# Vision tower on one core: values stored in DRAM by head class with a ones column, and loaded as diagonal blocks without a mask product

### Which function is being tuned?

```python
h = _L0_tok_ref(x, g1, b1, W_mlp, b_mlp, g2, b2)          # norm, 768 -> 256, norm
h = _layernorm(h + _L0_attn_ref(h, w_qkv, w_o, log_xi))
h = _layernorm(h + _L0_ffn_ref(h, gate_w, ...))
...
# in _L0_attn_ref: the part that the change touches
scores = jnp.einsum('bhqd,bhkd->bhqk', q, k) * dh ** (-0.5) + bias[None]
attn = jax.nn.softmax(scores, axis=-1)
out = jnp.einsum('bhqk,bhkd->bhqd', attn, v)
```

### What was edited?

Values go to DRAM as 18 slots of 17 (306 values a row): heads sorted by their number modulo 3, each followed by a one; two slots are spare. One transfer for each of the three classes writes the class's 6 slots of 17 (408 bytes) straight into its 36 partitions of `vbd`, whose other blocks were set to zero at the start. `mask_v`, its mask and the tile `vrep` are gone, and `attend` waits for the transfers. The load of a pair is issued four steps later in the SP program than before, since it now writes a buffer that `attend` reads. ScalarE copies the values of a tile in two instructions in place of one, and GpSimd sets `vs` and `vbd` at the start of the program. The weights of v are permuted on the way in.

```diff
+VROW = TRI * GROUPS * VW
+FIRST = 2 * GROUPS - 1
+V_ORDER = [h for c in range(TRI) for h in range(c, HEADS, TRI)]
...
-    v_dram = nc.dram_tensor("v_rows", (TOK, D), F32).ap()
+    v_dram = nc.dram_tensor("v_rows", (TOK, VROW), F32).ap()
...
-        vrep, _n = carve(_n, [PAIRS, 2, D], "r i d")
-        vbd, _n = carve(_n, [PAIRS, 2, HEADS, VW], "r i h w")
-        tmp, _n = carve(_n, [4, CT], "n t")
-        assert _n <= SHARED_W
+        vbd, _n = carve(SHARED_W - 2 * PAIRS * VROW, [PAIRS, 2, TRI, GROUPS, VW], "r i c g w")
+        tmp, _n = carve(0, [4, CT], "n t")
+        assert _n <= A_SLOTS * PATCH
...
             def load_v(t, n, u):
-                wait(sp, S["v_masked"], t - PAIRS + 1)
+                wait(sp, S["pv_mm"], t - PAIRS + 1)
                 for c in range(TRI):
-                    sp.dma_start(vrep[c * SEQ:(c + 1) * SEQ, u % PAIRS, :, :],
-                                 part_of(v_dram, t, 2 * SEQ).rearrange("(i k) d -> k i d", k=SEQ)).then_inc(vrep_in[u % PAIRS], 16)
+                    sp.dma_start(vbd[c * SEQ:(c + 1) * SEQ, u % PAIRS, :, c, :, :].rearrange("p i g w -> p i (g w)"),
+                                 part_of(v_dram, t, 2 * SEQ)[:, c * GROUPS * VW:(c + 1) * GROUPS * VW]
+                                 .rearrange("(i k) d -> k i d", k=SEQ)).then_inc(v_in[u % PAIRS], 16)
...
-            walk_pairs(sp, [(load_v, 0), (store_last, SETUP + 3), (set_pads, 0)])
+            walk_pairs(sp, [(load_v, SETUP), (store_last, SETUP + 3), (set_pads, 0)])
...
+            pool.memset(vs, 1.0).then_inc(S["v_ones"], 1)
+            pool.memset(vbd, 0.0).then_inc(S["v_zero"], 1)
...
-            def mask_v(t, n, u):
-                r = u % PAIRS
-                pool.wait_ge(vrep_in[r], 16 * TRI * (2 * n + u // PAIRS + 1))
-                wait(pool, S["pv_mm"], t - PAIRS + 1)
-                if isinstance(t, int) and t == 0:
-                    pool.tensor_copy(vbd[0:TRI * SEQ, :, :, :, DH].rearrange("p r i h -> p (r i) h"),
-                                     v_mask.rearrange("p (a h) -> p a h", a=1).to_broadcast([TRI * SEQ, CI, HEADS]))
-                for i in range(2):
-                    last = pool.tensor_tensor(
-                        vbd[0:TRI * SEQ, r, i, :, 0:DH], vrep[0:TRI * SEQ, r, i, :].rearrange("p (h d) -> p h d", h=HEADS),
-                        v_mask.rearrange("p (h a) -> p h a", a=1).to_broadcast([TRI * SEQ, HEADS, DH]), ALU.mult)
-                last.then_inc(S["v_masked"], 1)
...
-            walk_pairs(pool, [(shift, SETUP), (mask_v, SETUP)], tail)
+            walk_pairs(pool, [(shift, SETUP)], tail)
...
-                act.activation(vs[:, u, :], banks[6][:, 0:D], ACT.Copy).then_inc(S["v_out"], 1)
+                if isinstance(t, int) and t == 0:
+                    act.wait_ge(S["v_ones"], 1)
+                heads = banks[6][:, 0:D].rearrange("p (h d) -> p h d", h=HEADS)
+                act.activation(vs[:, u, 0:FIRST, 0:DH], heads[:, 0:FIRST, :], ACT.Copy)
+                act.activation(vs[:, u, FIRST + 1:HEADS + 1, 0:DH], heads[:, FIRST:, :], ACT.Copy).then_inc(S["v_out"], 1)
                 act.wait_ge(S["v_out"], t + 1)
-                act.dma_start(rows_of(v_dram, t), vs[:, u, :]).then_inc(v_stored[u], 16)
+                act.dma_start(rows_of(v_dram, t), vs[:, u, :, :].rearrange("p s w -> p (s w)")).then_inc(v_stored[u], 16)
...
-                pe.wait_ge(S["v_masked"], t + 1)
+                pe.wait_ge(v_in[u % PAIRS], 16 * TRI * (2 * n + u // PAIRS + 1))
...
-                                         vbd[0:k, u % PAIRS, i, g * TRI:g * TRI + heads, :].rearrange("p h w -> p (h w)"),
+                                         vbd[0:k, u % PAIRS, i, 0:heads, g, :],
...
-        "w_q": chunks(w_q), "w_k": chunks(w_k), "w_qs": chunks(w_qs), "w_ks": chunks(w_ks), "w_v": chunks(w_v),
+        "w_q": chunks(w_q), "w_k": chunks(w_k), "w_qs": chunks(w_qs), "w_ks": chunks(w_ks), "w_v": chunks(w_v.reshape(D, HEADS, DH)[:, V_ORDER].reshape(D, D)),
```

More of the change, by code:

```diff
@@ L72 @@
 _n = 0
-for _name, _w in (("ident", P), ("k_heads", PACK), ("v_heads", HEADS), ("cos", SEQ), ("sin", SEQ),
+for _name, _w in (("ident", P), ("k_heads", PACK), ("cos", SEQ), ("sin", SEQ),
                   ("causal", SEQ), ("dist", SEQ), ("decays", HEADS), ("experts", EXPERTS), ("groups", NGROUP),
@@ L205, in program @@
                  "h_sum h_stats h_var h_rstd h_normed h_scaled h_ready h_turned hT_out v_mm v_out "
-                 "qk_mm k_mul q_mul k_rot q_rot kexp_out q_out v_masked p_zero "
+                 "qk_mm k_mul q_mul k_rot q_rot kexp_out q_out v_ones v_zero p_zero "
                  "scores_mm biased maxed shifted exped p_turned pT_out pv_mm sum_inv attended "
@@ L217, in program @@
         x_in, xT_in, h_stored, v_stored = ([sem(f"{n}{u}") for u in range(A_SLOTS)] for n in ("x_in", "xT_in", "h_stored", "v_stored"))
-        vrep_in, a_stored = [sem(f"vrep_in{r}") for r in range(PAIRS)], [sem(f"a_stored{u}") for u in range(4)]
+        v_in, a_stored = [sem(f"v_in{r}") for r in range(PAIRS)], [sem(f"a_stored{u}") for u in range(4)]
         a_in, h_in = ([sem(f"{n}{u}") for u in range(2)] for n in ("a_in", "h_in"))
@@ L241, in program @@
         hs, _n = carve(_n, [A_SLOTS, D], "u n")
-        vs, _n = carve(_n, [A_SLOTS, D], "u n")
+        vs, _n = carve(_n, [A_SLOTS, TRI * GROUPS, VW], "u s w")
         hTs, _n = carve(_n, [A_SLOTS, DC, P], "u c n")
-        assert _n <= SHARED_W
+        assert _n <= SHARED_W - 2 * PAIRS * VROW
         kexp0, _n = carve(2 * PACK * CT, [2, PACK, CT], "a h t")
-        vrep, _n = carve(_n, [PAIRS, 2, D], "r i d")
-        vbd, _n = carve(_n, [PAIRS, 2, HEADS, VW], "r i h w")
-        tmp, _n = carve(_n, [4, CT], "n t")
-        assert _n <= SHARED_W
+        vbd, _n = carve(SHARED_W - 2 * PAIRS * VROW, [PAIRS, 2, TRI, GROUPS, VW], "r i c g w")
+        tmp, _n = carve(0, [4, CT], "n t")
+        assert _n <= A_SLOTS * PATCH
         sc = sb("sc", [P, 2, HEADS, SEQ])
@@ L366, in _ @@
             sp.wait_ge(S["zeros_set"], 1)
+            sp.wait_ge(S["v_zero"], 1)
             pads = sent.rearrange("(b m) n -> b m n", m=P)
@@ L493, in _ @@
             tail = walk(pool, TILES, [(power("x_var", "x_rstd", ve, rs, A_SLOTS), 0), (power("h_var", "h_rstd", ve2, rs2, A_SLOTS), 1), (h_affine, 2)], A_SLOTS, hold=True)
-            v_mask = const["v_heads"][0:TRI * SEQ, :]
-            pool.wait_ge(S["consts_in"], 16)
-            def mask_v(t, n, u):
-                r = u % PAIRS
-                pool.wait_ge(vrep_in[r], 16 * TRI * (2 * n + u // PAIRS + 1))
-                wait(pool, S["pv_mm"], t - PAIRS + 1)
-                if isinstance(t, int) and t == 0:
-                    pool.tensor_copy(vbd[0:TRI * SEQ, :, :, :, DH].rearrange("p r i h -> p (r i) h"),
-                                     v_mask.rearrange("p (a h) -> p a h", a=1).to_broadcast([TRI * SEQ, CI, HEADS]))
-                for i in range(2):
-                    last = pool.tensor_tensor(
-                        vbd[0:TRI * SEQ, r, i, :, 0:DH], vrep[0:TRI * SEQ, r, i, :].rearrange("p (h d) -> p h d", h=HEADS),
-                        v_mask.rearrange("p (h a) -> p h a", a=1).to_broadcast([TRI * SEQ, HEADS, DH]), ALU.mult)
-                last.then_inc(S["v_masked"], 1)
             def shift(t, n, u):
@@ L1317, in shape_constants @@
     put("k_heads", p // DH % PACK == np.arange(PACK)[None])
-    put("v_heads", (p < TRI * SEQ) & (np.arange(HEADS)[None] % TRI == p // SEQ))
     pos = np.arange(SEQ, dtype=np.float32)
```

### Where does the old version spend its time?

One profiled execution on the slowest core, in us unless ns is written; L12 is line 12 of the kernel. 1 busy time (PEld: TensorE's weight loads), 2 busy tenths in 40 slices (PEclk: granted clock), 3 DMA queues, 4 the chain that ended last, 5 costly groups with the idle time before them and its releaser, 6 DMA issues.

```text
span 776.7 us, 18234 instructions
## 1 busy us (share of the span) xinstructions
PE 644.0 (83%) x4372; PEld 530.3 (68%) x4373; DVE 448.5 (58%) x1611; ACT 303.1 (39%) x634; POOL 419.7 (54%) x495
## 2 busy tenths in 40 slices
PE   5777789999987786766733999999999999996585
PEld 4666666777775675655612878878888888885463
DVE  3744437888864887887742454544554455554474
ACT  0112145566553767666401333333333333332022
POOL 2445536666670477777770454555555555556121
PEclk9999999999996889999756999999999999999698
DMA  7666627565552334342232567676666665553795
GB/s 257 212 211 210 208 70 194 158 150 145 143 135 90 89 124 138 121 132 99 98 107 76 169 208 235 185 242 188 215 210 214 203 183 159 166 156 110 282 370 207
DMA packets 85817, 133.36 MB, mean 172 GB/s; under 512 B 13585, under 2 KB 65041, under 8 KB 85777
## 3 DMA queue, kind: packets, MB, share of 16 engines
q1 hardware_dynamic: 67152, 91.32, 40.1%
q0 software_dynamic: 13440, 36.83, 12.8%
q10 hardware_dynamic: 5184, 4.72, 1.8%
HBM read 134.21 MB, written 54.83 MB: 243 GB/s over the span
## 4 chain that ended last, share of the span: by engine, by line
PE 26%; issue 26%; SPq 17%; POOL 15%; DVE 6%; DMA 6%; ACT 3%; POOLq 0%; DVEq 0%; ACTq 0%
PE bank L1271 7%; SPq L432 6%; SPq L424 5%; POOL shared L507 5%; SPq L103 4%; PE bank L1215 4%; PE bank L1287 3%; POOL dispatched_rows L527 3%; POOL rs L478 3%; DMA shared<-patches 3%; POOL sc L515 2%; PE bank L1081 2%; PE bank L1249 2%; ACT dsp L645 2%; DMA xe<-dispatched_rows 2%
## 5 line engine op out<-in xcount | busy, mean ns | idle before, releaser
L537 POOL DMA_INDIRECT expert_rows<-shared,ids x172 | 164.9, 959 | 147.0 <-DVE shared L1040 116.2
L1271 PE MATMUL bank<-shared,pr 128*128 x688 | 163.6, 381 | 0.0
L1271 PEld LDWEIGHTS bank<-shared,pr 128*128 128x128 f32 x688 | 124.7, 191 | 13.6
L1030 DVE TENSOR_SCALAR kept_ids<-xe,lowest,cst 128x1 uint32<-128x1 uint32 x172 | 39.1, 269 | 158.9 <-ACT pr L660 158.9
L527 POOL DMA_INDIRECT dispatched_rows<-dsp,desti x108 | 106.3, 984 | 32.6 <-issue 31.7
L478 POOL TENSOR_TENSOR rs<-ve,minus_half 128x1 f32<-128x1 f32 x72 | 42.3, 588 | 124.8 <-DVE ve L727 123.1
L654 ACT ACTIVATE pr<-bank 128x512 f32<-128x512 f32 x86 | 51.3, 597 | 107.8 <-PE bank L1249 107.7
L1287 PE MATMUL bank<-shared,pr 128*128 x344 | 88.4, 380 | 0.0
L660 ACT ACTIVATE pr<-bank 128x256 f32<-128x256 f32 x86 | 33.0, 383 | 99.2 <-PE bank L1271 99.2
L1249 PE MATMUL bank<-cst,xe 128*128 128x128 f32 x344 | 53.5, 279 | 18.2 <-DMA xe<-dispatched_rows 17.8
L1249 PEld LDWEIGHTS bank<-cst,xe 128*128 128x128 f32 x344 | 42.1, 143 | 31.7 <-issue 14.7
(11 more groups left out here) (168 smaller groups left out, 1192.4 us busy)
## 6 DMA issues: line engine op xcount, KB each, us to landing
shared<-w_moe SPq DMA_DIRECT2D x172, 384.0 KB
xe<-dispatched_rows SPq DMA_DIRECT2D x172, 129.0 KB
shared<-expert_rows SPq DMA_DIRECT2D x18, 768.0 KB, 6.4
dispatched_rows<-xe SPq DMA_DIRECT2D x65, 129.0 KB, 3.0
shared<-patches_t SPq DMA_DIRECT2D x18, 384.0 KB, 3.5
shared<-patches SPq DMA_DIRECT2D x18, 384.0 KB, 4.1
shared<-v_rows SPq DMA_DIRECT2D x96, 72.0 KB
expert_rows<-shared,ids POOLq DMA_INDIRECT x172
```

The lines of the kernel that those rows point to most:

```text
L537: pool.indirect_dma_start(ys, bass.IndirectOffsetOnAxis(ap=ids2[:, u, i:i + 1], axis=0), ye[:, u, i, :], None).then_inc(y_sent[u], 16)
L1271: last = pe.matmul(banks[2 + u % 2][:, i * 2 * INTER:(i + 1) * 2 * INTER], xeT[:, u % 2, i, c, :], w[:, c * 2 * INTER:(c + 1) * 2 * INTER] ...
```

### How long did it take before?

| what | value |
|---|---|
| time, median of 3 runs | 776.63 us (773.25 to 777.06) |
| the profiled execution, its own time and its span | 778.56 us, span 776.7 us |
| busy in the span: PE, DVE, POOL, ACT | 83%, 58%, 54%, 39% |
| first stage, 0 to about 115 us | in 0 to 80 us: PE busy 58.61, POOL 33.60, ACT 12.57 |
| attention, 120 to 160 us | PE 38.97, DVE 34.03, POOL 26.21, ACT 23.55, DMA share 0.65 |
| attention, 160 to 200 us | PE 39.82, DVE 32.99, POOL 26.89, ACT 22.91, DMA share 0.58 |
| POOL memset of 2592 values a partition, at the start | 2.26 us |
| loads of `v_rows` before, a pair | 3 issues on the SP queue, 1.2 to 1.5 us |

### What was expected?

The prediction took TensorE to bound the attention stage. Its terms, -1.4 - 0.5 + 0.2, gave about -1.7 us from 776.63 us; it predicted 775.0 us, range 771.0 to 778.5.

### Did it help?

Change in run time: +0.87%.

The changed kernel is slower: 784.02 us (median of 10 runs, 781.3 to 788.31) against 777.12 us for the kernel before in the same comparison (773.25 to 781.5). The ratio is 1.0087, with a 95% interval of 1.0064 to 1.011. The profiled execution took 785.1 us.

A forecast was written before the change was run, and what follows sets the result against it.

The forecast's parts named there:

- What bounds the stage: Attention stage, about 116 to 232 us: TensorE binds, busy 39.82 of 40 us from 160 to 200 us.
- The mask product removed: Attention stage: only eight short steps without a projection gain, 0.18 us of TensorE idle time each, 1.4 us in all.
- the first pairs: First pairs of the attention stage, where TensorE still waits: another 0.5 us gained.
- The step that failed: Loads of values in the attention stage: they start after the pair four back is attended, still some 10 us ahead of use.
- The strongest way to the other side: Attention stage: later loads of 408-byte pieces queue behind pads, `attend` waits 0.3 us in 32 pairs, 786 us; slower: chance 0.10.
- What was added at the start: Program start: memsets of 3366 values a partition fit into the 14.04 us in which GpSimd is idle.
- The second copy: ScalarE, each tile: only the last one delays the attention stage, by about half of the single copy's 0.38 us.

### Why was the prediction wrong?

The prediction said 1.7 us faster, and the kernel became 6.9 us slower, 784.02 against 777.12 us.

The main cause: the queue of SyncE (the SP queue), which issues all transfers of the attention stage, needs at least as much time for a pair of images as TensorE does, and the change took away the distance that had hidden this. A pair has seven issues: three loads of values, two stores of attended rows, and two pads, transfers of 129 KB that set to zero rows of `dispatched_rows` to which tokens are sent later. These seven took 3.70 us before and 3.91 us after, and 3.89 and 4.09 us in the mean of fourteen steps of the loop, against 3.7 us of TensorE for a pair with its share of the projections and 2.3 us in the last pairs, which have none. With the two pads of a pair joined in one transfer, so one issue less and the same bytes, the changed kernel came down from 784.02 to 774.93 us, and the attention stage from 124.84 to 118.08 us (118.74 before the change).

- **What bounds the stage.** The prediction said TensorE, from distances of 4.12 and 2.55 us between groups of score products with next to no idle time. That was right for the kernel before in the middle of the stage, but it looked at compute engines alone. The SP queue is not counted as busy on the page, and it was just as full: with the two pads of a pair in one transfer, the kernel before itself gained 0.49% (ratio 0.9951).
- **The mask product removed.** The prediction did not believe the 5% that the chain put on the mask product, and gave its removal 1.4 us and the first pairs 0.5 us. The first part was right: GpSimd's idle time ahead of the shift rose by 43.1 us as 41.7 us of products went. The size was too large still: with the pads moved out of the stage in both versions, the stages are 116.50 us with the mask product and 116.07 us without it, a difference that one profile each can't tell from nothing.
- **The step that failed.** The prediction said that the loads, which now start only when the pair four back has been attended, come "still some 10 us ahead of use". The figure itself held at the start of the loop, where a load was issued at 163.82 us for an `attend` at 173.49 us, 9.7 us ahead (22.1 us before the change). What failed is the "still": it left out the time that the issuing queue needs. A load stands in line with stores and pads, and the distance was down to 4.1 us twelve pairs later and to 2.7 us at the last: that load was issued at 237.89 us, for a product that began at 240.59 us. TensorE waited 7.3 us ahead of `attend` in five places, and the stage grew by 6.1 us.
- **The issues that got dearer.** Not foreseen at all: each class of heads has its own column offset, and in the loop it is added to a register ahead of the second and the third load. The three loads went from 1.24 to 1.44 us. With the offset left out, and so with wrong values for two of the three classes, the kernel took 779.12 us and the stage 121.00 us, 3.8 us less. Some 2.4 to 3 us of this are the offset's, 0.16 to 0.2 us in each of 15 steps; another 1.2 us is that two single issues in the last steps happened to be shorter.
- **The strongest way to the other side.** The prediction named later loads of 408-byte pieces that queue behind the pads, put it at 0.3 us in each of 32 pairs, 786 us, and gave a slower kernel a chance of 0.10. The queueing was right and the size close. The pieces were not the reason, since their number and the bytes stayed the same when joined pads took the loss away. The Trainium skill's page "DMA: Bandwidth & Descriptors", section Specifications, puts line rate at pieces of 512 bytes and more; the packets under that size rose here from 13585 to 20496, and no run shows a cost of it. Nor was each pair late: the waits came in five places, from 219 us on, where TensorE's steps are short.
- **What was added at the start.** The memsets fit into GpSimd's idle time, as forecast: it still had 11.67 us idle ahead of its first real work at 18.53 us. The second copy took 0.23 us and the first 0.32 us, against 0.38 us for the single one. The first score products began at 115.82 us before and at 117.03 us after, but kernels with the same first stage as the changed one began them anywhere from 113.51 to 117.77 us, so that 1.2 us can't be put on the change.

The rows of the first work of GpSimd in the changed kernel, and of the first of its two copies:

```profile
18.53 0.56 POOL L484 TENSOR_TENSOR rs<-ve,minus_half 128x1 f32<-128x1 f32 x1 [11.67 <-DVE ve L721]
```

```profile
114.57 0.32 ACT L559 ACTIVATE shared<-bank 128x176 f32<-128x176 f32 x1 [1.14 <-PE bank L1091]
```

Putting the load back to its old place in the SP program, four steps earlier, does not help: with it the changed kernel took 789.58 us. The buffer that the load fills is now read by `attend` itself, four pairs long, so an early load only blocks the stores behind it, and VectorE waited 25.4 us for those. Before the change the masked copy was a second set of four buffers between the load and `attend`, and this is what the change gave up with the product.

What stays open: why a few issues take 0.6 to 1.9 us in place of 0.4, and how much of the 6.1 us is theirs; they stand in every profile, in those without a loss too. And with the mask product or without it, the kernels with relieved queues can't be told apart in total time.

### What carries over to other kernels?

Count the issues of a DMA queue for each step of a loop as you count an engine's work, and set the sum beside the engine that binds: the page does not show a queue as busy. Do this for the shortest steps too, here the last pairs. A copy between a load and its use is also a buffer, and taking it away shortens the distance over which late transfers stay unseen, here from 22.1 to 9.7 us. When such a change loses, first save issues (two transfers into one, no offset that a register must carry) before you look at bytes.

### What did the runs show of the hardware?

An issue on the SP queue cost more in a loop than in unrolled code. In the unrolled part of the changed kernel a step of seven issues took 3.02 us (150.14 - 147.12), 0.43 us each; in the loop it took 3.91 us (221.06 - 217.15), 0.56 us each, with register moves and additions between the issues. The unrolled step, from the SP queue of the changed kernel:

```profile
147.12 1.27 SPq L382 DMA_DIRECT2D shared<-v_rows  x3
148.44 0.78 SPq L389 DMA_DIRECT2D attended_rows<-ao  x2
149.26 0.84 SPq L377 DMA_DIRECT2D dispatched_rows<-xe  x2
150.14 1.27 SPq L382 DMA_DIRECT2D shared<-v_rows  x3
```

The size of a transfer hardly showed in its issue: 0.39 us for 258 KB of pads in one, 0.35 us for 129 KB. Single issues were far longer now and then: in each of the eight profiles six to ten issues between 112 and 245 us took over 0.6 us, the longest 1.86 us. The Trainium skill's page "DMA: Bandwidth & Descriptors", section "Issuing engines are not separate DMA queues", says that initiating DMAs on several engines only saves the sequencer's time, "which is usually small relative to the DMA itself". Here that time decided: 3.91 us of issues for a pair, while the 16 DMA engines were busy for a share of 0.48. The Trainium skill's page "Perfetto Trace Analysis", section DMA Optimizations, says that balancing transfers over the engines that can issue them may help where that work is the bottleneck; no run here tried another queue.
